# Attention and routing with three batches in flight, LN1's root by ln and exp, four accumulators and spread weight loads

**Profiler page.** The page is one execution under the profiler, slowest core; times in us unless marked ns, Lnnn a source line. Parts: engine busy times, 40 slices in busy tenths (PEclk is TensorE's granted clock), DMA queues, the critical chain, the costliest instruction groups (busy, mean ns, idle before and its releaser), DMA issues.

```text
span 312.4 us, 5849 instructions
## 1 busy us (share of the span) xinstructions
PE 265.5 (85%) x1870; PEld 229.4 (73%) x1871; DVE 156.3 (50%) x780; ACT 93.5 (30%) x264; POOL 144.7 (46%) x135
## 2 busy tenths in 40 slices
PE   6587888787787899999999997996998989999590
PEld 2576767676686778898989886785897878898470
DVE  6814566655564512655555442442445455552456
ACT  1165443444440112233333321222222333333100
POOL 8000366676667300155535343553454567888400
PEclk9789999999996899999999999598999999999977
DMA  5999999999932021199999999999999976645674
GB/s 186 399 418 397 290 346 361 407 310 308 333 119 87 29 65 50 29 260 303 313 285 264 277 287 263 260 271 276 257 285 294 281 176 99 86 49 64 185 233 153
DMA packets 37661, 73.05 MB, mean 234 GB/s; under 512 B 5216, under 2 KB 24038, under 8 KB 37632
## 3 DMA queue, kind: packets, MB, share of 16 engines
q1 hardware_dynamic: 27744, 60.73, 62.9%
q0 software_dynamic: 9472, 11.90, 19.4%
q10 hardware_dynamic: 416, 0.07, 0.2%
HBM read 49.78 MB, written 23.92 MB: 236 GB/s over the span
## 4 chain that ended last, share of the span: by engine, by line
DMA 50%; PE 27%; DVE 12%; ACT 5%; issue 4%; DVEq 0%; POOLq 0%; SPq 0%
DMA acc<-ctx_all,tok 47%; PE bank L531 4%; PE bank L455 3%; PE bank L545 2%; PE bank L634 2%; PE bank L497 2%; PE bank L479 2%; DMA ctxT_sb<-acc 2%; PE bank L538 2%; PE bank L523 2%; DMA x_sb<-in_x 1%; PE bank L438 1%; PE bank L594 1%; PE bank L546 1%; PE bank L507 1%
## 5 line engine op out<-in xcount | busy, mean ns | idle before, releaser
L421 POOL DMA_INDIRECT acc<-ctx_all,tok x64 | 91.2, 1425 | 100.7 <-DMA acc<-ctx_all,tok 51.3
L634 PE MATMUL bank<-xT,gu_ring 128*112 128x96 f32 (+1 forms) x768 | 91.4, 270 | 0.6 <-DVE xT L989 0.6
L634 PEld LDWEIGHTS bank<-xT,gu_ring 128*112 128x112 f32 (+1 forms) x768 | 86.1, 186 | 0.9 <-issue 0.8
L410 POOL DMA_INDIRECT slot_rows<-rows,slot x48 | 46.9, 977 | 50.8 <-issue 40.7
L1002 DVE TENSOR_TENSOR h<-sg,bank 112x96 f32<-112x96 f32 x64 | 16.2, 254 | 70.2 <-ACT sg L768 70.0
L776 ACT ACTIVATE ctx_all<-bank,wslot 96x256 f32<-96x256 f32 x64 | 30.1, 470 | 65.9 <-DMA acc<-ctx_all,tok 42.3
L643 PE MATMUL bank<-d_main,h 112*96 112x256 f32 x128 | 40.3, 397 | 8.8 <-DVE h L1003 8.6
L644 PE MATMUL bank<-d_rem,h 96*96 96x256 f32 x128 | 39.6, 391 | 0.0
L768 ACT ACTIVATE sg<-bank 112x192 f32<-112x192 f32 x64 | 20.9, 327 | 49.6 <-PE bank L634 46.0
L989 DVE COPY xT<-bank 128x192 f32<-128x192 f32 x64 | 22.9, 357 | 8.8 <-PE bank L620 2.2
L644 PEld LDWEIGHTS bank<-d_rem,h 96*96 96x96 f32 x128 | 21.6, 169 | 7.4
(11 more groups left out here) (150 smaller groups left out, 317.8 us busy)
## 6 DMA issues: line engine op xcount, KB each, us to landing
gu_ring<-in_w_gu SPq DMA_DIRECT2D x32, 704.0 KB, 8.2
d_main<-in_w_d SPq DMA_DIRECT2D x32, 224.0 KB, 8.8
slot_rows<-fill SPq DMA_DIRECT2D x2, 3264.0 KB, 18.7
rows<-slot_rows SPq DMA_DIRECT2D x32, 204.0 KB, 7.8
d_rem<-in_w_d SPq DMA_DIRECT2D x32, 128.0 KB, 10.3
acc<-zeros SPq DMA_DIRECT2D x3, 1024.0 KB, 21.7
acc<-ctx_all,tok POOLq DMA_INDIRECT x64, 6.8
ctxT_sb<-acc SPq DMA_DIRECT2D x1, 1024.0 KB, 5.9
```

Of the source, the lines that this page charges most:

```text
L410: g.indirect_dma_start(out=slot_rows, out_offset=bass.IndirectOffsetOnAxis(ap=slot[:, b, k:k + 1], axis=0), in_=rows[:, b, :], in_offset=N ...
L421: g.indirect_dma_start(out=accs[k], out_offset=bass.IndirectOffsetOnAxis(ap=tok[:, e:e + 1], axis=0), in_=y[:, e % YRING, :], in_offset=No ...
L634: ins = mm(ps_gu(e % 2)[0:m, c, :], gu_ring[:, e % WRING, k, m0:m0 + m], xT[e % 2][:, k, :], start=(k == 0), stop=(k == KD - 1))
```

**Old kernel.**

| what | value |
| --- | --- |
| the profiled execution's time, and its span | 314.2 us, 312.4 us |
| TensorE, share of the span busy with matmuls | 85% |
| VectorE, ScalarE, GpSimd | 50%, 30%, 46% |
| mean granted TensorE clock, as a share of full speed | 0.95 |
| TensorE busy from 60 to 80 us (attention) | 15.8 of 20 us |
| last matmul for batch 7's attention (L455) starts | 85.3 us |
| the first expert's up matmuls (L634) start | 126.3 us |
| the shared matmuls after the last expert (L531) start | 287.4 us |
| DMA packets' share of the 16 engines, 135 to 255 us | 1.03 to 1.09 |
| the same, 255 to 275 us | 0.58 |
| scatter-adds, median from issue to landing, and the longest | 6.8 us, 9.6 us |

**Computes.**

```python
x = x + tanh(g_xattn) * attention(layernorm(x), ctx, wq, wk, wv, wo)
h = layernorm(x)
scores = softmax(h @ gate.T)                       # 64 experts in 8 groups
# keep the 3 groups with the highest maximum, then the 6 best experts
topk_w, topk_i = top_k(where(in_best_groups, scores, 0), 6)
pos = cumsum(one_hot(topk_i), axis=0)[...] - 1     # place of the token in its expert
slot = topk_i * 96 + minimum(pos, 95)              # the last place takes the overflow
buf[slot] = h[token]
out = (silu(buf @ Wg.T) * (buf @ Wu.T)) @ Wd.T     # for each of the 64 experts
y = sum_k(out[slot] * topk_w)
shared = (silu(h @ Sg.T) * (h @ Su.T)) @ Sd.T
return x + tanh(g_ffn) * (y + shared)
```

**Patch.** Attention is split over more steps: in step t TensorE turns the normalised input of batch t+1, projects and scores batch t, turns the probabilities and attends for batch t-1, and does x2's transposes and the logits for batch t-2, the positions for batch t-3. Keys are projected before queries. ScalarE and VectorE follow the same order. LN1's inverse root is no longer thirteen small operations of VectorE but Ln and Exp on ScalarE, whose table for them is loaded ahead; both gates come in one load. A fourth accumulator is cleared, used and added. Refills of weights are spread over the pairs: the 23 refills are asked for after pairs 0 to 27 in place of 0 to 22. The padding of d_rem is cleared by VectorE in two halves inside steps 0 and 1 and no longer by GpSimd. At the end the shared expert's last two batches are summed in PSUM with the overflow rows.

```diff
-NACC = 3
+NACC = 4
+PAIRS = E // LOAD
+ACC_AT = 12
 def acc_of(e):
-    return e % NACC if e <= E - 4 else (E - e) % 2
+    return e % NACC if e < E - 4 else e % 2
+def refills(m):
+    return [i + WLOADS for i in range(PAIRS - WLOADS) if i + i * 5 // (PAIRS - WLOADS - 1) == m]
...
         acc_sb = [x_sb[:, :, :],
                   w4_sb[:, :, :, :].rearrange("p n k d -> p (n k) d"),
-                  ctxT_flat.rearrange("p (b d) -> p b d", d=D)]
+                  ctxT_flat.rearrange("p (b d) -> p b d", d=D),
+                  gu_ring[:, ACC_AT:ACC_AT + 3, :, :].rearrange("p n k c -> p (n k c)")[:, 0:B * D].rearrange(
+                      "p (b d) -> p b d", d=D)]
...
-            for e in range(0, E, LOAD):
-                if e + XRING < E:
-                    sp.wait_ge(tok_ready, e + LOAD)
-                    load_rows(e + XRING)
-                if e + WRING < E:
-                    sp.wait_ge(y_ps, e + LOAD)
-                    load_weights(e + WRING)
-
-            sp.wait_ge(x1_ready, B)
-            for k in (2, 0):
+            for m in range(PAIRS):
+                if m + XLOADS < PAIRS:
+                    sp.wait_ge(tok_ready, (m + 1) * LOAD)
+                    load_rows((m + XLOADS) * LOAD)
+                for n in refills(m):
+                    sp.wait_ge(y_ps, (m + 1) * LOAD)
+                    load_weights(n)
+
+            for k in (2, 3, 0):
                 sp.wait_ge(added[k], 16 * adds_of(k))
                 sp.dma_start(acc_sb[k], acc_v[k]).then_inc(acc_in[k], 16)
...
# TensorE
-            for t in range(B):
-                _, s2, s3 = stages(t)
-                queries(t)
-                if s2:
-                    attended(t - 1)
-                if s3:
-                    positions(t - 2)
-                project_all(t)
-                if s2:
-                    turn_x2(t - 1)
-                scores(t)
-                values(t)
-                if s2:
-                    logits(t - 1)
-                turn_probs(t)
-                attend(t)
+            for t in range(-1, B + 1):
+                each(t, keys)
+                each(t - 2, turn_x2)
+                each(t - 1, turn_probs)
+                each(t - 3, positions)
+                each(t - 2, logits)
+                each(t - 1, attend)
+                each(t, queries)
+                each(t - 1, attended)
+                each(t + 1, turn_xn)
+                each(t, scores)
+                each(t, values)
...
             for b in range(SH_EARLY, B):
                 shared_up(b)
-            for b in range(SH_EARLY, B):
-                shared_down(b)
...
             for b in range(B):
-                ins = mm(ps_ov(b), owT[:, b * P:(b + 1) * P], r_sb[:, :], start=True, stop=True)
+                late = b >= SH_EARLY
+                if late:
+                    shared_down(b, ps_ov(b))
+                ins = mm(ps_ov(b), owT[:, b * P:(b + 1) * P], r_sb[:, :], start=not late, stop=True)
...
# ScalarE
+            act.wait_ge(g_in, 16)
+            a.activation(th[:, :], gates[:, :], ACT.Tanh).then_inc(th_ready, 1)
+            a.preload_act_table_set("natural_log_exp_and_others")
+            def ln1_root(b0, b1):
+                act.wait_ge(ln1_mv, b1)
+                a.activation(ln_of1[:, b0:b1], mv1[:, b0:b1, 1], ACT.Ln, bias=eps[:, 0:1]).then_inc(lnv1_ready, 1)
+                act.wait_ge(lnv1_ready, 2 if b0 else 1)
+                a.activation(rstd1[:, b0:b1], ln_of1[:, b0:b1], ACT.Exp, scale=-0.5).then_inc(rstd1_ready, 1)
...
+            for t in range(-1, B + 2):
+                each(t - 2, x2_T)
+                each(t - 1, probs_T)
+                each(t, key_T)
                 if t == 0:
+                    ln1_root(FIRST, B)
+                each(t + 1, normalise)
+                each(t - 2, routing_exp)
+                each(t - 1, attended_T)
+                each(t, query_T)
+                each(t + 1, xn_T)
+                each(t - 1, rstd)
...
+                each(t, softmax)
+                each(t, values)
...
# VectorE
             for t in range(B + 2):
...
+                each(t - 1, residual)
+                each(t, score_max)
+                each(t - 2, choose_experts)
+                each(t - 1, normalised)
+                each(t - 2, finish_rows)
+                each(t - 2, rank)
+                each(t - 1, logit_max)
+                each(t, score_sum)
+                if t < 2:
+                    half = slice(t * WRING // 2, (t + 1) * WRING // 2)
+                    V.memset(d_rem[REM:REM_PAD, half, :], 0.0).then_inc(pads_ready, 1)
+                each(t - 2, slots)
+                each(t - 1, best_experts)
...
+            for n, k in enumerate((2, 3)):
+                dve.wait_ge(acc_in[k], 16)
...
+                V.tensor_tensor(x1[:, :, :], x1[:, :, :], acc_sb[k], ALU.add).then_inc(sum_ready, 1)
+                shared_h(SH_EARLY + n)
```

More of the change, by code:

```diff
@@ L80, in apart, with build @@
     eng.wait_ge(always, 1)
-def stages(t):
-    return t < B, 1 <= t <= B, 2 <= t
+def refills(m):
+    return [i + WLOADS for i in range(PAIRS - WLOADS) if i + i * 5 // (PAIRS - WLOADS - 1) == m]
 def expert_stages(s):
     return s < E, 1 <= s <= E, 2 <= s
-def build(nc, x, ctx, ctxT, w4, gateT, g_xattn, g_ffn, w_gu, w_d, sguT, sdT, out):
+def build(nc, x, ctx, ctxT, w4, gateT, g_both, w_gu, w_d, sguT, sdT, out):
     slot_rows = nc.dram_tensor("slot_rows", [SLOTS, ROW], F32, kind="Internal").ap()
@@ L311, in _, with load_weights @@
             sp.dma_start(ctx_all[:, FIRST:B, :], ctx_v[:, FIRST:B, :]).then_inc(ctx_rest, 16)
-            def load_weights(e):
-                q, n = e % WRING // LOAD, e // LOAD
+            def load_weights(n):
+                q = n % WLOADS
                 to = slice(q * LOAD, (q + 1) * LOAD)
@@ L324, in load_rows @@
                              ).then_inc(xr_in[q], 16)
-            for e in range(0, 4 * LOAD, LOAD):
-                load_weights(e)
+            for n in range(4):
+                load_weights(n)
             sp.dma_start(sguT_sb[:, :, :, :], sguT).then_inc(sh_in, 16)
@@ L334, in _ @@
                 sp.dma_start(accs[k].rearrange("(p n r) d -> p n (r d)", p=P, n=2), zero_src).then_inc(accs_empty, 16)
-            for e in range(4 * LOAD, WRING, LOAD):
-                load_weights(e)
+            for n in range(4, WLOADS):
+                load_weights(n)
             sp.wait_ge(slots_empty, 32)
@@ L440, in project, with turn_xn @@
                 return ins
-            def queries(b):
+            def turn_xn(b):
                 pe.wait_ge(xn_ready, b + 1)
+                at_least(pe, k_ready, b)
                 at_least(pe, xnT_ready, b)
@@ L465, in positions, with keys @@
                 mm(ps_left, from_here[:, :], chosen[:, b, :], start=True, stop=True).then_inc(pos_ps, 1)
-            def project_all(b):
+            def keys(b):
                 if b == 0:
@@ L470, in project_all, with queries @@
                 pe.wait_ge(xnT_ready, b + 1)
-                at_least(pe, q_ready, b)
+                project(b, ps_k, 1).then_inc(k_ps, 1)
+            def queries(b):
+                at_least(pe, v_ready, b)
                 project(b, ps_q, 0).then_inc(q_ps, 1)
-                at_least(pe, k_ready, b)
-                project(b, ps_k, 1).then_inc(k_ps, 1)
             def values(b):
@@ L540, in shared_up, with shared_down @@
                 ins.then_inc(sh_rest_ps, 1)
-            def shared_down(b):
+            def shared_down(b, to=None):
                 pe.wait_ge(sh_h, 2 * b + 2)
+                last_one = to is None
+                to = ps_ysh(b) if last_one else to
                 for c in range(2):
-                    mm(ps_ysh(b), h_sh[b % 2][:, c, :], sdT_sb[:, c, :], start=(c == 0), stop=False)
-                mm(ps_ysh(b), h_rest[b % 2][:, :], sdT_sb[0:SH_REST, 2, :], start=False, stop=True).then_inc(sh_d_ps, 1)
+                    mm(to, h_sh[b % 2][:, c, :], sdT_sb[:, c, :], start=(c == 0), stop=False)
+                mm(to, h_rest[b % 2][:, :], sdT_sb[0:SH_REST, 2, :], start=False, stop=last_one).then_inc(sh_d_ps, 1)
             pe.wait_ge(cst, 1)
@@ L550, in _, with each @@
             pe.wait_ge(cst, CONSTANTS)
-            for t in range(B):
-                _, s2, s3 = stages(t)
-                queries(t)
-                if s2:
-                    attended(t - 1)
-                if s3:
-                    positions(t - 2)
-                project_all(t)
-                if s2:
-                    turn_x2(t - 1)
-                scores(t)
-                values(t)
-                if s2:
-                    logits(t - 1)
-                turn_probs(t)
-                attend(t)
-            attended(B - 1)
-            positions(B - 2)
+            def each(b, work):
+                if 0 <= b < B:
+                    work(b)
+            for t in range(-1, B + 1):
[10 more added lines that the diff above has]
+                each(t, values)
```

(124 more changed lines are left out.)

27 lines of the change are left out of this document (6 added, 21 removed).

**Outcome.** Change in run time: -9.0%.

The changed kernel takes 285.6 us in the median of ten runs (280.9 to 293.0); the kernel before, run beside it, takes 315.7 us (309.8 to 321.0). The ratio is 0.910, with a 95% interval of 0.902 to 0.917: faster by 30 us. The profiled execution took 282.3 us with a span of 280.5 us, beside a span of 312.4 us before. The predicted 291 us is 5 us above the median.

What follows compares the result with a forecast made beforehand. The prediction took VectorE's chain to bound attention and landing scatter-adds on the accumulators to bound the experts. Savings of 2, 6, 12 and 4 us sum to 24, from 314 or 318 us: 290 to 294, predicted 291, range 280 to 303.

Steps and rivals of the forecast that it cites:

- LN1's root: Start, before the first normalise: VectorE's root from 6.31 to 10.19 us becomes under 2 us, so about 2 us go.
- this head start passes on: From LN1 into attention: the about 2 us gained before the first batch count in full in the total.
- Attention: Attention steps: 9.1 us become about 7.9; eight give back 10 us, extra step and memsets take 4, so 6 us.
- VectorE as the limit: Attention with three batches in flight: VectorE's long chain of small operations holds the step at about 7.9 us.
- The experts: Stage of 64 experts: 161 us against TensorE's 145; the 16 us between are the accumulators, 12 expected back.
- the stall: Expert stage: three scatter-adds go out, GpSimd idles until the first lands, and the ring of eight results fills.
- let the spread refills only shorten the landing of adds: Expert stage: spread loads shorten the landing, beside four adds in flight; together 12 of 16 us back.
- 3.2 us an add: Expert stage before: 9.5 us for three adds, 3.2 us an expert; four in flight at the same landing make 2.4.
- The strongest rival in the prediction: Expert stage: full DMA engines lengthen each landing by a third, giving 319 us; within 2% 0.06, slower 0.03.
- The end: The 25 us behind the experts: no backlog, shared expert's last adds gone, one more load and add; 4 us less.
- The shared expert: Stage between attention and the experts: the prediction gave its length no term; only its last adds count, at the end.
- The sum of 24 us: Whole kernel: LN1 2, attention 6, experts 12 and end 4 us, taken from 314 or the median of 318.

**Why the prediction was nearly right, and where it was not.**

The main cause of the 30 us is in the expert stage and takes two parts of the change at once. With the fourth accumulator and the spread refills alone, put on the kernel before, the kernel took 296.1 us beside 313.6, 17.5 us less; the fourth accumulator by itself gave 8.7 us and the spread refills none. Most of the other 12 to 13 us comes from the settled steps of attention, 10.7 us between the two profiled executions, and some from the end. No run changed attention alone, but the gain repeats: batch 7's last attention matmuls start at 73.1 to 75.1 us in all four profiled kernels with the new steps, and at 85.3 to 85.5 us in all four with the old steps and the old LN1.

How it works: with three accumulators, adds into the same one stand in line, and one add goes out per 2.59 us where TensorE needs 2.26 us for an expert; the ring of eight results fills, ScalarE waits 42 us for landed adds, and TensorE stops and, after stops of 2.2 and 2.4 us, also runs slower for a while. In the kernel before, the granted clock was 0.60 from 194 to 202 us, between the levels of 1.2 and 2.4 GHz, and the up matmuls of one expert took 2.55 us in place of 1.40 (length, busy time of each engine, granted clock, DMA share, GB/s):

```profile
194.00:202.00 8.00, 6.04 (x22) 4.94 (x23) 2.97 (x16) 2.29 (x6) 4.22 (x3) 0.60 1.08 270
```

That price goes away with the stops: the clock is at 1.00 in every window of the new expert stage. With four accumulators but refills at once the next wait in line comes out: row loads of 204 KB share SyncE's queue with refills of 1,056 KB that now come every 5.1 us and pile up there, a row load lands in 11.7 us, and TensorE's loads wait 15 to 17 us for rows. Spreading the refills brings the landing to 7.4 us and that wait to nothing. Refills at once with the row loads moved to ScalarE's queue take the wait away too: 148.5 us for the experts and a ratio of 0.912, beside the whole change's 0.910.

Point by point:

- LN1's root: the prediction took 2 us off the start. The first normalise starts 4.1 us earlier, 3.0 of them from the root (0.9 us in place of 3.9) and 1.1 from x, whose statistics start at 4.19 in place of 5.31 us. But by the last attention matmuls of batch 0 nothing of it is left: they start at 21.5 to 22.4 us in the timelines of the four kernels with the new steps, at 21.6 to 21.8 us in four with the old. The step that failed is that this head start passes on: in the new order batch 0's scores stand behind batch 1's normalise, and that behind a root that waits for the rest of x until 10.7 us. In the old order, with the new root and the single gate load alone, 2.7 us passed on to batch 7, and the kernel was 0.7% faster (interval -0.2 to 1.6%).
- Attention: it forecast a step of 7.9 us, held by VectorE, and 6 us in all. The step is 7.0 us, TensorE holds it, busy 19.5 of 20 us, and from batch 0 to batch 7 it gives 11.3 us. Here the step that failed is VectorE as the limit: it was busy 18.0 us of these 20. With LN1 it forecast 8 us up to batch 7, and 10.3 came: one error took back part of the other. The first steps gave only 0.6 us; the last matmuls of batches 0 and 2 lie 17.5 us apart, 3.5 more than two settled steps. Some 1.6 of the 3.5 us go with the clock: it was 0.67 from 35 to 39 us and 0.87 from 39 to 42, and with the same attention in the kernel whose row loads go by ScalarE's queue, at 1.00 from 24 to 42 us, the two batches took 15.9 us. For the rest, the rows show the second clearing of d_rem, 1.98 us, in VectorE's queue ahead of batch 0's choice of experts and batch 1's LN2 (timelines of VectorE and TensorE after):

```profile
28.57 1.98 DVE L945 MEMSET d_rem<- 32x2304 f32 x1 [0.53 <-issue]
...
34.62 0.41 DVE L835 TENSOR_SCALAR rows<-x,mv,rstd 128x256 f32<-128x256 f32 x1
```

```profile
35.08 0.44 PE L488 MATMUL bank<-ident,rows 128*128 128x128 f32 x2 [1.80 <-DVE rows L835]
```

  TensorE stood 1.80 us for the normalised rows, and as long in that other kernel. That the clearing causes this was not tried by a run.
- The experts: it found the stall (three adds, then GpSimd idle until the first lands) and forecast 12 of 16 us back. All 16 came back, but about 5 of them (an estimate) were the low clock of that one execution: stretches of TensorE's work that take 3.29 and 2.26 us at full clock took 6.47 us from 195.96 us on and 4.00 from 215.82 on. With three accumulators put back into the changed kernel the stage took 156.8 us at a clock of 1.00 throughout, 11.7 more than 145.1. What failed is the step that put the whole 16 us on the accumulators and let the spread refills only shorten the landing of adds. The fourth accumulator alone leaves 157.1 us of 161.1, in an execution of 307.2 us where four took 297.9 to 312.0; TensorE's rows were the second limit, hidden as long as the adds held it back. The forecast of 12 also rests on 3.2 us an add, read from one cycle of three adds in 9.5 us. Over the whole stage the adds went out one per 2.59 us: at 3.2 us, 64 would have taken 202 us. In the changed kernel they go out nearly at TensorE's pace, one per 2.30 us.
- The strongest rival in the prediction, DMA engines so full that a fourth add only lengthens the landings, is ruled out as a limit: the landing went from 6.8 to 7.0 us in the changed kernel, at the same share of 1.03 to 1.11. A part of it is true where refills are not spread: with four accumulators an add then lands in 8.3 to 9.1 us.
- The end: 4 us forecast, 3.5 measured. The last add goes out 5.1 us behind the last expert, before 7.3; the rest of the 3.5 us was not taken apart.
- The shared expert was left out, and is 2.1 us shorter. That is the clock of one execution and no gain that a run shows: with the old order the stage took 41.0 us at a granted clock of 0.83 from 95 to 115 us, 39.7 to 39.9 us in three kernels at 0.91, and 38.3 us in one at 1.00, where the changed kernel took 38.9 at 1.00.

The sum of 24 us was 8 us short of the 31.9 us between the spans: 4 us in the experts, 2 in LN1 and attention together, 2 in the shared expert, which was luck of the clock.

**What to carry to other kernels.**

When one wait is lifted, look at the next load in line before sizing the gain: compare each load's landing with the time left until it is needed, at the faster pace. A small load that is needed soon should not stand on the same queue behind large ones that are needed late, where these can pile up; ask for the large ones later, or give the small one another queue. And a resource used in turn (here an accumulator) needs at least as many copies as its landing divided by the pace of the consumer, with room for the late ones: three for 6.8 us and 2.27 us an expert left none for landings of up to 9.6 us, four were enough at 7.0 us, and at 9.1 us they were just too few (GpSimd then waited 39.6 us and ScalarE 15.8).

**What the runs showed of the hardware.**

- Loads issued by one engine share a line, and a small one pays for what has piled up in it: a row load of 204 KB landed in 2.9 us in the median of the four at a quiet time, in 7.4 us with a refill every 5.6 us, and in 11.7 us with one every 5.1 us. Most row loads had a refill right ahead of them in both cases.
- A DMA share above 1 did not mean that nothing more could be carried. With the row loads on ScalarE's queue a refill was issued every 4.6 us (118.1 to 219.0 us for 22 steps) and the data moved at 285 to 293 GB/s, at a share of 1.08 to 1.09; at the same share the kernel before moved 267 to 276 GB/s between 155 and 215 us.
- Two 0.5 KB loads of the gates on ScalarE's queue or one of 1 KB made a difference to the first load of x beside them: its 256 KB landed in 4.2 to 4.4 us in the four profiled kernels with two, and in 2.8 to 2.9 us in the five with one. Why was not tried.
